# One wait moved, signals merged, a gate on early loads, and a ring of nineteen buffers in a deformable convolution with whitening

## The diff under test

Between the two halves of a gather, GpSimd waits on a count of turned blocks (`psT_full`) in place of the gram's. TensorE signals once for two convolved rows and once for two banks, and the readers wait accordingly. SyncE waits for the last store of image 0's rows before it loads pieces 7 to 15 of image 1. The output pass has a ring of 19 buffers, seven of them filled before the last image's stage, and its loops are unrolled.

```diff
-        row_full = [[sem(f"row_full{j}{r}") for r in range(ROWS)] for j in range(2)]
+        rows_full = [[sem(f"rows_full{j}{h}") for h in range(2)] for j in range(2)]
-        psT_full = [sem(f"psT_full{j}") for j in range(2)]
+        psT_full = sem("psT_full")
-        psO_full = [sem(f"psO_full{j}") for j in range(2)]
+        psO_full = sem("psO_full")
...
+        y_buf += [mem[:, :, :, :].rearrange("p c j n -> p (c j n)") for mem in xr_mem]
+        y_buf += [samp_mem[:, :, :, :].rearrange("p j r n -> p (j r n)")]
+        assert len(y_buf) == NB
... (SyncE, load_second)
+                    if n == EARLY:
+                        eng.wait_ge(v_st[1], PAIRS // 2 * 32 + 16)
                     eng.wait_ge(st0_used, len(AGAIN) if before is None else PAIRS + before + 1)
... (SyncE, ahead of the last image's stage)
+            eng.wait_ge(rows_full[1][1], B * PAIRS + 1)
+            eng.wait_ge(st_used, (B - 2) * PAIRS + 1)
+            for j in range(2):
+                eng.wait_ge(v_st[j], B * (PAIRS // 2) * 32 + 16)
+                eng.wait_ge(x1_st[j], (PAIRS // 2) * 16 + 16)
+            for n in range(IDLE):
+                load_y(n)
+            image(B - 2, B - 1, None, None)
 
             for j in range(2):
                 eng.wait_ge(psG_full[j], B * PAIRS + GRAM_FULL)
                 eng.wait_ge(x1_st[j], B * (PAIRS // 2) * 16 + 16)
-                eng.wait_ge(v_st[j], B * (PAIRS // 2) * 32 + 16)
-            for j in range(NY):
-                eng.dma_start(y_buf[j], x1_v[0, :, y_half[j], y_at[j]:y_at[j] + YB]).then_inc(piece_ld[j], 16)
-            with eng.Fori(1, B) as b:
-                for j in range(NY):
-                    eng.wait_ge(y_st[j], b * 16)
...
+            for n in range(IDLE, NB):
+                load_y(n)
+            for n in range(NB, B * NY):
+                eng.wait_ge(y_st[n % NB], n // NB * 16)
+                load_y(n)
... (VectorE, conv_out)
-                    eng.wait_ge(row_full[j][r], b * PAIRS + i + 2)
+                    if k == 0:
+                        eng.wait_ge(rows_full[j][r // 2], b * PAIRS + i + 2)
... (VectorE, residual)
+                eng.wait_ge(psO_full, (b * PAIRS + i) * 2 + j + 2)
                 for o in range(CC):
-                    eng.wait_ge(psO_full[o], (b * PAIRS + i) * 2 + j + 2)
... (GpSimd, gather)
                     if t == NH:
 
-                        eng.wait_ge(psG_full[j], b * PAIRS + i + GRAM_FULL - 2)
+                        eng.wait_ge(psT_full, b * (4 * PAIRS) + i * 4 + 2 * j + TURN_FULL - 8)
... (TensorE, conv_rows)
-                    mm.then_inc(row_full[j][r], 1)
+                    if k == 1:
+                        mm.then_inc(rows_full[j][r // 2], 1)
... (TensorE, turn_samples; out_conv and turn_x1 likewise)
-                    mm.then_inc(psT_full[c], 1)
+                mm.then_inc(psT_full, 1)
... (ScalarE, samples_out; x1_out likewise)
+                eng.wait_ge(psT_full, samples_turn(b, i, j) + TURN_FULL + 1)
                 for h in range(CC):
-                    eng.wait_ge(psT_full[h], samples_turn(b, i, j) + 1)
```

More of the change, by code:

```diff
@@ L37 @@
 SAMP_FREE = 4
+TURN_FULL = 9
 GRAM_FULL = 3
@@ L44 @@
 NY = CC * PIX // YB
+NB = 19
+IDLE = 7
 GN1 = 8
@@ L195, in deform_zca_kernel @@
         piece_ld = [sem(f"piece_ld{j}") for j in range(NY)]
+        y_ld = [*piece_ld, *(sem(f"y_ld{n}") for n in range(NY, NB))]
+        y_ld_from = [2 * 16 if n < NY else 0 for n in range(NB)]
         y_mm = sem("y_mm")
         y_add = sem("y_add")
-        y_st = [sem(f"y_st{j}") for j in range(NY)]
+        y_st = [sem(f"y_st{n}") for n in range(NB)]
         small = tsum[:, :, :].rearrange("p r n -> p (r n)")
@@ L386, in load_a @@
                 src = pixels(b, i)
-                eng.wait_ge(row_full[1][ROWS - 1], b * PAIRS + i)
+                eng.wait_ge(rows_full[1][1], b * PAIRS + i)
                 alone(eng)
@@ L420, in load_second @@
                     before = freed_by(n)
+                    if n == EARLY:
+                        eng.wait_ge(v_st[1], PAIRS // 2 * 32 + 16)
                     eng.wait_ge(st0_used, len(AGAIN) if before is None else PAIRS + before + 1)
                     if before is None and n >= 2:
-                        eng.wait_ge(row_full[1][ROWS - 1], PAIRS - 2 + n % 4)
+                        eng.wait_ge(rows_full[1][1], PAIRS - 2 + n % 4)
                     alone(eng)
@@ L452, in first_conv, with load_y @@
                 load_a(0, 0, 0)
-            run(eng, image, first_conv)
+            def load_y(n):
+                b, j = divmod(n, NY)
+                eng.dma_start(y_buf[n % NB], x1_v[b, :, y_half[j], y_at[j]:y_at[j] + YB]).then_inc(y_ld[n % NB], 16)
+            image(None, None, None, 0)
+            first_conv()
+            image(None, None, 0, 1)
+            image(None, 0, 1, 2)
+            with eng.Fori(1, B - 2) as b:
+                image(b - 1, b, b + 1, b + 2)
+            image(B - 3, B - 2, B - 1, None)
+            eng.wait_ge(rows_full[1][1], B * PAIRS + 1)
[6 more added lines that the diff above has]
+            image(B - 2, B - 1, None, None)
             for j in range(2):
@@ L458, in _ @@
                 eng.wait_ge(x1_st[j], B * (PAIRS // 2) * 16 + 16)
-                eng.wait_ge(v_st[j], B * (PAIRS // 2) * 32 + 16)
-            for j in range(NY):
-                eng.dma_start(y_buf[j], x1_v[0, :, y_half[j], y_at[j]:y_at[j] + YB]).then_inc(piece_ld[j], 16)
-            with eng.Fori(1, B) as b:
-                for j in range(NY):
-                    eng.wait_ge(y_st[j], b * 16)
[L465 to L470, removed]
+            for n in range(IDLE, NB):
[3 more added lines that the diff above has]
+                load_y(n)
+            for n in range(NB):
+                eng.wait_ge(y_st[n], (B * NY - 1 - n) // NB * 16 + 16)
         @block.vector
@@ L926, in _ @@
                                        bz_sb[:, c:c + 1], ALU.mult, ALU.add))
-            with eng.Fori(0, B) as b:
+            for b in range(B):
                 eng.wait_ge(y_add, b * NY + Y_FREE)
                 for c in range(CC):
-                    eng.tensor_scalar(amap[:, c, :], pw[:, c, :], rs[:, c, bass.ds(b, 1)], None,
+                    eng.tensor_scalar(amap[:, c, :], pw[:, c, :], rs[:, c, b:b + 1], None,
                                       ALU.mult).then_inc(map_v, 1)
-                    eng.tensor_copy(cnow[:, c:c + 1], cst[:, c, bass.ds(b, 1)]).then_inc(map_v, 1)
+                    eng.tensor_copy(cnow[:, c:c + 1], cst[:, c, b:b + 1]).then_inc(map_v, 1)
                 eng.wait_ge(map_v, (b + 1) * (2 * CC))
-                alone(eng)
                 for j in range(NY):
@@ L939, in _ @@
                     for k in range(YB // 512):
-                        part = y_buf[j][:, k * 512:(k + 1) * 512]
+                        part = y_buf[(b * NY + j) % NB][:, k * 512:(k + 1) * 512]
                         ins = eng.scalar_tensor_tensor(part, y_bank[j % 2][k][:, :],
@@ L947, in _ @@
         def _(eng):
-            for free in (st_used, *row_full[0], *row_full[1], *psO_free,
-                         *psO_full, psG_free, *psA_free, psI_free, v_dup):
+            for free in (st_used, *rows_full[0], *rows_full[1], *psO_free,
+                         psO_full, psG_free, *psA_free, psI_free, v_dup):
                 eng.sem_inc(free, 1)
@@ L955, in _ @@
                 eng.sem_inc(free, SAMP_FREE)
+            eng.sem_inc(psT_full, TURN_FULL)
             eng.sem_inc(y_add, Y_FREE)
@@ L1152, in out_conv @@
                                         sampT[:, h, :], start=(h == 0), stop=(h == CC - 1))
-                    mm.then_inc(psO_full[o], 1)
+                mm.then_inc(psO_full, 1)
             def turn_x1(b, i, m, q, j):
@@ L1166, in turn_x1 @@
                                                xr[m][j][:, c, row * W:(row + 1) * W], ident[:, :])
-                    mm.then_inc(psT_full[h], 1)
+                mm.then_inc(psT_full, 1)
             def gram_block(b, i, m, q, j):
@@ L1256, in _ @@
             whiten_tensor(eng)
-            with eng.Fori(0, B) as b:
+            for b in range(B):
                 eng.wait_ge(map_v, (b + 1) * (2 * CC))
-                alone(eng)
                 for j in range(NY):
-                    eng.wait_ge(piece_ld[j], b * 16 + 48)
+                    n = b * NY + j
+                    eng.wait_ge(y_ld[n % NB], y_ld_from[n % NB] + n // NB * 16 + 16)
                     eng.wait_ge(y_add, b * NY + j - 1 + Y_FREE)
@@ L1265, in _ @@
                         mm = eng.matmul(y_bank[j % 2][k][:, :], amap[:, y_half[j], :],
-                                        y_buf[j][:, k * 512:(k + 1) * 512], start=True, stop=True)
+                                        y_buf[n % NB][:, k * 512:(k + 1) * 512], start=True, stop=True)
                     mm.then_inc(y_mm, 1)
@@ L1310, in samples_out @@
             def samples_out(b, i, m, q, j):
-                eng.wait_ge(psO_full[CC - 1], (b * PAIRS + i) * 2 + j + 1)
```

(10 more changed lines are left out.)

## What the kernel has to compute

```python
# layer 0, on xn = group_norm(x, 32 groups)
offsets = conv2d(xn, offset_w, offset_b, 1)              # 3x3, 2 * 4 channels
mod = 1.0 + tanh(conv2d(xn, mod_w, mod_b, 1))            # 3x3, 4 channels
v = conv2d(xn, kv_w, kv_b, 0)[:, C:]                     # 1x1
sampled = bilinear(v, grid + offsets) * mod
x = x + conv2d(sampled, out_w, out_b, 0)                 # 1x1
# layer 1, on xn = group_norm(x, 32 groups)
cov = einsum('gim,gjm->gij', xc, xc) / M + EPS * eye     # xc = xn less its mean
e, w = eigh(cov)
proj = einsum('gik,gk,gjk->gij', w, rsqrt(e), w)
x = x + (proj @ xc) * weight + bias
```

## Baseline

| what | value |
|---|---|
| median of three runs | 6087.87 us |
| the profiled execution, its span | 6094.94 us, 6093.2 us |
| VectorE busy | 4889.0 us (80%) |
| TensorE busy | 4250.4 us (70%) |
| GpSimd busy | 3903.8 us (64%) |
| ScalarE busy | 945.0 us (16%) |
| chain that ended last | GpSimd 61%, issue 20%, VectorE 5%, DMA 5%, TensorE 4% |
| store of v rows (`v<-vring`, 256 of 1 MB), issue to landing, median | 10.2 us |
| bytes moved, mean | 1600.70 MB, 263 GB/s |

### Profiler output for the unedited kernel

How to read it: one execution, slowest core, us unless ns; L and a number is a source line. 1 busy time by engine, 2 the same in 40 slices (tenths; PEclk the granted TensorE clock), 3 DMA queues, 4 the chain that set the end, 5 groups by cost and what they waited for, 6 DMA issues and landing times.

```text
span 6093.2 us, 65522 instructions
## 1 busy us (share of the span) xinstructions
PE 4250.4 (70%) x16382; PEld 2670.9 (44%) x16382; DVE 4889.0 (80%) x12986; ACT 945.0 (16%) x1820; POOL 3903.8 (64%) x4120
## 2 busy tenths in 40 slices
PE   6677677777777777776777677777777454459776
PEld 3444445444444444444544444444444333344332
DVE  7898889888898889888988898888888665557554
ACT  1111111111111111111111111111111111100000
POOL 0177777777777777777777777777777777730000
PEclk9888888889888889888988898889998777779999
DMA  7888787888788778787877788777777554459999
GB/s 257 277 267 263 259 263 257 262 262 264 251 269 263 258 258 270 258 263 246 281 258 259 251 270 267 255 259 236 236 240 227 164 165 155 160 208 391 427 427 407
DMA packets 898763, 1600.70 MB, mean 263 GB/s; under 512 B 82864, under 2 KB 607792, under 8 KB 864816
## 3 DMA queue, kind: packets, MB, share of 16 engines
q0 software_dynamic: 196608, 537.13, 26.3%
q10 hardware_dynamic: 583472, 537.74, 25.9%
q1 hardware_dynamic: 118528, 524.32, 25.4%
HBM read 1061.99 MB, written 536.87 MB: 262 GB/s over the span
## 4 chain that ended last, share of the span: by engine, by line
POOL 61%; issue 20%; DVE 5%; DMA 5%; PE 4%; ACTq 3%; another core or an unknown queue 1%; POOLq 0%; SPq 0%; DVEq 0%; ACT 0%
POOL patch L1010 61%; ACTq L1404 3%; DMA out_dram<-patch 2%; DMA out_dram<-xs_mem 1%; PE psO L1265 1%; PE psA L1265 1%; DMA v<-vring 1%; PE psA L1119 1%; PE psT L1265 1%; DVE vring L566 1%; DMA patch<-x 1%; DVE patch L686 0%; DMA patch<-x_dram 0%; DMA patch<-v,index 0%
## 5 line engine op out<-in xcount | busy, mean ns | idle before, releaser
L1010 POOL DMA_INDIRECT patch<-v,index x4096 | 3894.6, 951 | 1503.9 <-issue 1503.0
L1119 PE MATMUL psA<-wB,xa_mem 128*128 128x364 f32 x3664 | 1407.6, 528 | 532.8 <-DVE taps L578 529.9
L686 DVE TENSOR_TENSOR patch<-patch,psI 128x384 f32<-128x384 f32 x2048 | 1036.2, 547 | 550.4 <-DMA patch<-v,index 529.3
L1119 PEld LDWEIGHTS psA<-wB,xa_mem 128*128 128x128 f32 x3664 | 735.7, 213 | 1098.9 <-DVE taps L578 729.1
L1179 PE MATMUL psG<-x1T 128*128 128x129 f32 x4096 | 687.9, 337 | 687.4 <-DVE gram L722 683.8
L1151 PE MATMUL psO<-sampT,wO_sb 128*128 128x512 f32 x2048 | 968.8, 618 | 1.6 <-ACT sampT L1315 0.8
L1179 PEld LDWEIGHTS psG<-x1T 128*128 128x128 f32 x4096 | 645.6, 248 | 716.0 <-DVE gram L722 397.2
L1298 ACT ACTIVATE vring<-vring 128x512 f32<-128x512 f32 x512 | 320.3, 626 | 2396.8 <-DVE vring L566 2396.8
L1151 PEld LDWEIGHTS psO<-sampT,wO_sb 128*128 128x128 f32 x2048 | 390.5, 201 | 399.3 <-issue 397.2
L1165 PE MATMUL psT<-ident,xr_mem 128*128 128x128 f32 x2048 | 307.5, 299 | 304.8 <-DVE xr_mem L713 301.8
L705 DVE TENSOR_TENSOR samp_mem<-patch,psI 128x256 f32<-128x256 f32 x1024 | 430.5, 420 | 60.4 <-DVE psI L701 6.8
(11 more groups left out here) (227 smaller groups left out, 2989.4 us busy)
## 6 DMA issues: line engine op xcount, KB each, us to landing
v<-vring ACTq DMA_DIRECT2D x256, 1024.0 KB, 10.2
xr_mem<-x_dram SPq DMA_DIRECT2D x130, 1024.0 KB, 6.5
x<-xr_mem ACTq DMA_DIRECT2D x128, 1024.0 KB
xa_mem<-x_dram SPq DMA_DIRECT2D x125, 1024.0 KB, 10.6
xs_mem<-x_dram SPq DMA_DIRECT2D x103, 1024.0 KB, 6.5
patch<-v,index POOLq DMA_INDIRECT x4096
patch<-x SPq DMA_DIRECT2D x64, 1024.0 KB, 15.6
out_dram<-patch ACTq DMA_DIRECT2D x64, 1024.0 KB, 49.1
```

The costliest lines, as they stand in the source:

```text
L686: eng.tensor_tensor(two, two, w4[:, 2 * v:2 * v + 2, 0:3].unsqueeze(3).to_broadcast([P, 2, 3, CG]), ALU.mult)
L1010: eng.indirect_dma_start(out=patch[n][:, t, :], out_offset=None, in_=v2_flat[k], in_offset=bass.IndirectOffsetOnAxis(ap=index[:, at:at + 1 ...
L1119: mm = eng.matmul(conv_bank[wide][r][:, 0:NA], row, wB[:, c, :], start=(c == 0), stop=(c == CC - 1))
```

## Forecast, written ahead of the run

GpSimd's gathers were taken to bound the kernel from 267.9 to 5409.9 us. The sum was 6088 - 17 (earlier start) - 7 (output pass) + 3 (coarser signals) = 6067 us, range 6052 to 6081.

## Timing with the edit

The edit hardly moved the run time (-0.38%).

The changed kernel takes 6065.06 us (median of eight runs, 6058.32 to 6070.61), the kernel before, in the same runs, 6086.90 us: a ratio of 0.9962, 95% interval 0.9951 to 0.9973, or 21.8 us less. The profiled executions, whose spans are 6093.2 and 6057.7 us, differ by more, 35.5 us.

The account below looks back on a forecast made before the run.

Parts of the forecast that it names:

- 17 us less at the start: Before the first gather: with nine image 1 loads held back, image 0's last store takes about 10.5 us, gathers start 17 us earlier.
- 7 us less at the end: Output pass: nineteen instead of sixteen pieces loaded ahead take 3.15 MB out of it, 7 us.
- 3 us more for coarser signals: At the start and after the last gather: waiting for two rows or banks delays the first reader, plus 3 us, an estimate.
- GpSimd bounds the kernel, so its moved wait is worth nothing: Gathers, 267.9 to 5409.9 us: GpSimd never waits long for the gram, so waiting for turned samples instead gains nothing by itself.
- The gate makes image 1's statistics late, and the ring of four patch buffers absorbs that: Image 1's statistics: roughly 15 us later; four patch buffers give GpSimd 80 us, expected to absorb it with little to spare.
- the route to a slower kernel: Late statistics put VectorE behind, the patch ring empties, GpSimd stalls by more than 24 us: 6108 us; slower given 0.05.

## Review

### Why the prediction was right, and where it was off

The prediction was 6067 us, from 17 us less at the start, 7 us less at the end and 3 us more for coarser signals. The kernel took 6065.06 us against 6086.90, 21.8 us less. The main cause is the gate on image 1's loads: the first gather waits for the last store of image 0's rows, and beside the loads this store moved 1.25 MB against their 9.10 and took 27.82 us, behind the gate it took 5.08. With the gate alone the kernel before took 6065.64 us (ratio 0.9963, 0.9951 to 0.9976), and with everything but the gate it took 6084.78 (0.9996, 0.9987 to 1.0006). The three parts that count, each measured by a kernel of its own, are the gate with 22.3 us less where 17 had been forecast, the merged signals with 5.5 us more instead of 3, and the larger ring with 6 to 7 us less instead of 7. That the forecast came within 2 us of the time is in part luck: it had the gate's gain and the signals' cost both too small.

- *GpSimd bounds the kernel, so its moved wait is worth nothing.* Right. The gathers follow one another at 5130.7 us / 4095 = 1.253 us, and the waits put down to TensorE sum to 1.8 us, 1.1 of them in one wait, which ended at 363 us and which the moved wait itself brought in. With the wait on the gram put back the kernel took 6071.29 us, a ratio of 0.9965 (0.9953 to 0.9978) to the kernel before on its chip, against 0.9962 for the change.
- *The gate lets the last store land in about 10.5 us instead of 27.82, and all gathers start 17 us earlier.* The mechanism was right, and the sum was close by two errors that cancel. The store took 5.08 us, not 10.5: the 10.5 was taken from an earlier store that itself shared the queues with loads, and here no load was left beside it. The first gather moved by 16.1 us only, because the store was issued 6.7 us later. With the gate alone on the kernel before it moved by 22.7 us.
- *The gate makes image 1's statistics late, and the ring of four patch buffers absorbs that.* Right. They were aggregated at 291.3 us instead of 273.1, 18.2 us later where 15 had been forecast, and the first sampled group came at 316.7 us instead of 297.8. The fifth block's gathers need the first buffer back at about 251.8 + 64 x 1.253 = 332 us, and VectorE's last addition out of it starts at 325.81. So some 6 of the 80 us were left, and the route to a slower kernel was real but was not taken. The one longer wait of GpSimd in this stage, 1.1 us, was not for a buffer but for turned samples, the moved wait:

```profile
325.81 0.42 DVE L732 TENSOR_TENSOR samp_mem<-patch,psI 128x256 f32<-128x256 f32 x1
...
361.10 1.04 PE L1169 MATMUL psT<-ident,samp_mem 128*128 128x128 f32 x8
...
362.95 0.94 POOL L1037 DMA_INDIRECT patch<-v,index  x1 [1.14 <-PE psT L1169]
```

With the wait on the gram put back, GpSimd waited for no engine there longer than the 0.3 us of its own issue.

- *Three more pieces loaded ahead take 7 us out of the output pass.* Right. The pass fell from 609.3 to 600.1 us, by 9.2. With the ring cut back to sixteen in the changed kernel it was 605.9 us, and the kernel took 6071.84 us, 6.8 more. So the ring is worth 6 to 7 us; the rest lies near what the old pass varied by, 606.9 to 609.3 us in three traces, and no run tells the early filling and the unrolled loops apart from it.
- *Coarser signals cost 3 us in all.* This term was mis-sized too: in the opening stage alone they cost 5 to 7 us. VectorE waits for the second of two rows before it evicts the first, and so hands TensorE's banks back later. Two pairs took 23.0 instead of 22.3 us, eight times over. Over the whole kernel, VectorE's evictions of convolved rows (`vring<-psA`) waited 44.9 us for TensorE instead of 30.2, and 28.0 with a signal for each row put back. The merged signals alone made the kernel before slower, 6093.45 us (ratio 1.0011, 1.0001 to 1.0021). With a signal for each row put back in the changed kernel the first gather came at 246.1 instead of 251.8 us. That kernel's ratio to the kernel before was 0.9953 (0.9936 to 0.9969): more is probably gained without this part of the change, though the interval overlaps that of the whole. On the same chip, the changed kernel with merged signals and its wait on the gram put back took 6071.29 us against its 6063.54, with no run of the one in the range of the other.

In the two profiled executions the terms are -16.1 at the start, +1.1 between the gathers and the output pass and -9.2 in it: -24.2 us, against -21.8 us timed. The profiled executions differ by 11.3 us more, which is in the length of the gathers; its cause stays open (see the last section).

### What to carry to other kernels

Where one engine runs without a pause from its first instruction to near the end, as GpSimd does here, an earlier start can count in full (22.7 us earlier made 22.3 us less with the gate alone): look at the chain just before its first instruction, not at the waits in the steady state. A transfer on which such a start hangs should be alone in the queues (here 5.08 us in place of 27.82), and a bulk load that is not urgent can wait for it, as long as the slack behind covers the delay (here four buffers are 80 us, and 6 were left). Merging two signals into one need not be free where producer and consumer are both nearly full, as in this opening stage with TensorE at 114 and VectorE at 101 us of 120.

### What the runs showed of the hardware

The time from the last gather to the output pass varied from 74.0 to 85.0 us, with nearly the same instructions. It holds eleven dependent Newton steps of small matmuls, whose pace follows the granted clock. In the chain of the kernel after, two steps are 2.6 us apart:

```profile
5426.22 0.50 PE psA L1097 x2
...
5428.84 0.50 PE psA L1097 x2
```

In that of the changed kernel without the gate, seven of the eleven take 3.84 us each:

```profile
5451.38 1.23 PE psA L1095 x4
...
5455.22 1.23 PE psA L1095 x4
```

The stretches (length, busy PE, PEld, DVE, ACT, POOL, clock, DMA share, GB/s), up to the first step, through the slow steps and, for the kernel after, behind them; first of that kernel, then of the one without the gate:

```profile
5400.00:5422.00 22.00, 10.46 (x60) 7.91 (x60) 12.29 (x44) 1.50 (x4) 0.00 (x0) 0.78 0.82 333
5422.00:5426.00 4.00, 3.26 (x12) 2.71 (x12) 1.63 (x8) 0.00 (x0) 0.00 (x0) 0.50 1.01 422
5426.00:5450.00 24.00, 17.11 (x110) 13.68 (x111) 13.21 (x55) 0.00 (x0) 0.00 (x0) 1.00 0.47 194
```

```profile
5425.00:5447.00 22.00, 10.24 (x60) 7.79 (x60) 12.31 (x44) 1.49 (x4) 0.00 (x0) 0.77 0.81 328
5447.00:5474.00 27.00, 22.81 (x84) 18.98 (x84) 10.96 (x43) 0.00 (x0) 0.00 (x0) 0.50 0.57 238
```

A granted clock of 0.50 is 1.2 GHz; 1.00 is 2.4 GHz, and the kernel without the gate has 0.99 from 5474 to 5484 us. Up to the first step TensorE had been busy for the same time in both, 10.46 and 10.24 of 22 us, and the first step ran at 1.2 GHz in both. Then the clock rose after one step in the one and after seven in the other. The Trainium skill, "TensorE: Matmul & The Clock Gate", Part 1, says that the clock is gated between these two levels by how busy the engine has been, and that the point of change varies from run to run. The traces show the two levels and a point that differs between kernels whose work there is the same; each kernel has one trace, so they do not show it for two executions of one kernel.

The number of slow steps goes with the length of the whole stretch. It is one in the three traces with 74.0, 74.4 and 75.1 us, five in that with 78.7, six with 80.3, seven with 82.1 and eight with 83.9 and 85.0 us. A slow step costs 3.84 - 2.61 = 1.23 us, so seven more of them are 8.6 of the 11 us, more than the ring is worth.

The median gather took 949 ns in the two kernels with all of TensorE's signals apart, and 946 in the four with merged ones (947 in two on another chip). In the profiled executions of these six, first to last gather took 5142.0 and 5145.4 us in the former and 5130.4 to 5132.5 in the latter, 10 to 15 us less. The timed executions do not show it: the merged signals alone would then have made the kernel some 5 us faster (6 us lost at the start, 11 won), and they made it 5.5 us slower, with an interval of 1.0001 to 1.0021. The profiled executions of the two kernels with 949 ns lie 8.0 and 13.8 us above the medians of their timed runs, those of the four with 946 ns between 7.7 below and 6.5 above. That would fit a cost of recording the signals, which only a profile has, but no run tells it apart; it stays open.
